# Value projection in three chunks of 128 rows, with a new order of the opening and of the last group

**Trace summary.** One profiled execution on the slowest core, in us unless ns is written; L12 is line 12 of the kernel. 1 busy time (PEld: TensorE's weight loads), 2 busy tenths in 40 slices (PEclk: granted clock), 3 DMA queues, 4 the chain that ended last, 5 costly groups with the idle time before them and its releaser, 6 DMA issues.

```text
span 422.6 us, 7962 instructions
## 1 busy us (share of the span) xinstructions
PE 372.2 (88%) x3026; PEld 286.0 (68%) x3026; DVE 265.8 (63%) x503; ACT 170.5 (40%) x364; POOL 132.5 (31%) x128
## 2 busy tenths in 40 slices
PE   1979999999999999999999998799889999985451
PEld 0668768689779789779789877799844554453230
DVE  1574999715998254999153999922764254227996
ACT  1254545532444331454431355440122212219893
POOL 1101445410443020435020343710251430226875
PEclk9979999999999999999999999899989999995555
DMA  7964004000001000002000002008790000100333
GB/s 224 319 155 98 0 2 172 1 2 2 0 18 54 2 2 0 0 0 70 0 0 0 2 2 101 0 2 327 279 396 3 2 0 2 41 0 19 98 86 109
DMA packets 6562, 27.36 MB, mean 65 GB/s; under 512 B 1158, under 2 KB 1286, under 8 KB 5246
## 3 DMA queue, kind: packets, MB, share of 16 engines
q1 hardware_dynamic: 6526, 26.90, 19.0%
HBM read 23.58 MB, written 3.28 MB: 64 GB/s over the span
## 4 chain that ended last, share of the span: by engine, by line
PE 64%; DVE 24%; issue 6%; ACT 4%; DMA 1%; POOL 0%; DVEq 0%; ACTq 0%; POOLq 0%
PE ps_mm L456 37%; PE ps_mm L800 5%; PE ps_heads L852 3%; PE ps_heads L828 3%; PE ps_heads L588 3%; DVE probs_t L1391 3%; DVE probs_t L1381 3%; DVE kv_arena L1383 2%; PE ps_pv L602 2%; DVE normed L1285 2%; DVE kv_arena L1724 2%; PE ps_heads L574 2%; ACT c_arena L1226 2%; DVE normed L1436 1%; PE ps_pv L814 1%
## 5 line engine op out<-in xcount | busy, mean ns | idle before, releaser
L1784 POOL TENSOR_TENSOR kv_arena<-kv_arena,probs_t 100x720 f32<-100x720 f32 x32 | 45.2, 1413 | 90.0 <-DVE probs_t L1396 88.9
L1010 ACT ACTIVATE kv_arena<-kv_arena 100x720 f32<-100x720 f32 x32 | 25.7, 802 | 64.3 <-DVE kv_arena L1383 64.3
L456 PE MATMUL ps_mm<-c_arena,wkv_arena 128*128 128x360 f32 x128 | 42.2, 471 | 0.0
L1752 POOL TENSOR_TENSOR ctx_l<-c_arena,ctx_h 128x360 fp32r<-128x360 f32 x16 | 14.2, 893 | 76.1 <-ACT ctx_h L988 76.1
L456 PEld LDWEIGHTS ps_mm<-c_arena,wkv_arena 128*128 128x128 f32 x128 | 23.2, 190 | 11.5 <-issue 0.9
L951 ACT ACTIVATE t_arena<-ps_mm,half_gate_b 128x400 f32<-128x400 f32 x16 | 9.5, 593 | 52.9 <-PE ps_mm L456 30.3
L1381 DVE TENSOR_REDUCE probs_t<-ps_heads 100x8 f32<-100x720 f32 x32 | 28.9, 902 | 2.9 <-PE ps_heads L574 2.7
L1019 ACT ACTIVATE kv_arena<-ps_heads 90x800 f32<-90x800 f32 x32 | 26.6, 832 | 9.2 <-PE ps_heads L588 9.1
L588 PE MATMUL ps_heads<-ident,kv_arena 100*90 100x100 f32 x256 | 28.0, 253 | 2.1 <-DVE kv_arena L1383 2.1
L1383 DVE TENSOR_TENSOR kv_arena<-ps_heads,probs_t 100x720 f32<-100x720 f32 x32 | 29.0, 908 | 1.1
L588 PEld LDWEIGHTS ps_heads<-ident,kv_arena 100*90 100x90 f32 x256 | 24.4, 126 | 7.9 <-issue 4.5
(11 more groups left out here) (192 smaller groups left out, 912.7 us busy)
## 6 DMA issues: line engine op xcount, KB each, us to landing
w_arena<-in_d SPq DMA_DIRECT2D x1, 4096.0 KB, 13.4
kv_arena<-in_d SPq DMA_DIRECT2D x1, 4096.0 KB, 14.8
out<-kv_arena SPq DMA_DIRECT2D x16, 200.0 KB
c_arena<-in_ctx_tail SPq DMA_DIRECT2D x4, 720.0 KB, 6.1
x<-in_x SPq DMA_DIRECT2D x1, 2400.0 KB
wkv_arena<-in_wk SPq DMA_DIRECT2D x1, 1024.0 KB, 5.0
a_arena<-in_wq SPq DMA_DIRECT2D x1, 1024.0 KB, 10.3
stage<-in_wv SPq DMA_DIRECT2D x1, 1024.0 KB, 9.6
```

What stands on the lines that cost most here:

```text
L456: mm = pe.matmul(bank[0:rows, 0:cols], lhs, rhs, start=(n == 0), stop=(n == len(mats) - 1))
L1010: act.activation(w, w, ACT.Exp, scale=SCALE).then_inc(raised, 1)
L1752: pool.tensor_tensor(ctx_l[c % 2][:, :, 0:rows], raw, ctx_h[c % 2][:, :, 0:rows].bitcast(F32), ALU.subtract).then_inc(ctx_low_made, 1)
L1784: pool.tensor_tensor(w, w, inv, ALU.mult).then_inc(divided, 1)
```

**Starting point.**

- median of 3 runs: 420.86 us (419.3 to 422.95)
- profiled execution, its time: 424.39 us
- profiled execution, span: 422.6 us
- TensorE (PE) busy: 372.2 us, 88% of the span
- VectorE (DVE) busy: 265.8 us, 63%
- ScalarE (ACT) busy: 170.5 us, 40%
- GpSimd (POOL) busy: 132.5 us, 31%
- chain that ended last: PE 64%, DVE 24%, issue 6%, ACT 4%

**Computes.**

```python
x = rmsnorm(layernorm(x_in), norm_w)
q = x @ wq.T
k = memory @ wk.T
v = memory @ wv.T
attn = softmax(where(mask, q k^T * scale, -inf))
x1 = x_in + sigmoid(x @ wg.T) * ((attn @ v) @ wo.T)
x2 = layernorm(x1)
thought = layer_norm(x2[:, -1, :]) @ agg_w + agg_b
for _ in range(4):
    thought = thought + gelu(layer_norm(thought) @ d1_w + d1_b) @ d2_w + d2_b
gate = sigmoid(x2 @ gate_w + gate_b)
out = x1 + layer_norm(x2 + gate * (thought @ bc_w + bc_b))
```

**Modification.** The values of a group, 360 rows of context, are projected in three chunks of 128 rows: 116, 128 and 116 of them are those of a value, and the rest repeats other rows. `ctx_pieces` lays the pieces of two batches beside each other when ScalarE makes the high part and GpSimd the low part; after the projection `keep_v` copies the rows back to their batches in seven copies instead of four. Pieces start at partitions 0, 32, 64 or 96. The slot of the fourth value tile goes to the attention gate's projections.

In the opening, each batch's variance and root are made by themselves, two key projections instead of three stand ahead of the first transposes of x, the parts of wq are split in pairs, and six warming products are made instead of eight. In the last group the output projection stands ahead of three of the four first feed-forward gates (`gate(0, 1)` to `gate(0, 3)`), two of the statistics of the group before are made later, and two others move into the `thought` steps. `normalise2` is a scalar_tensor_tensor with the root broadcast instead of a tensor_scalar. The diff is cut to its core (of TensorE's `body` only the new order, of the second and the last group, stands there); ScalarE, VectorE and GpSimd follow TensorE's new order.

```diff
-HEAT = 8
+HEAT = 6
...
-        self.v_tiles = len(self.chunks) if full else GB
+        self.v_tiles = 3
...
+        def ctx_pieces(geo, c, split):
+            if geo.full:
+                first, rows = geo.chunks[c]
+                raw = ctx_t[:, 0:KD * M].rearrange("p (k n) -> p k n", k=KD)
+                return [(split[:, :, 0:rows], raw[:, :, first:first + rows])]
+            raw = ctx_t[:, 0:KD * TKEYS].rearrange("p (k n) -> p k n", k=KD)
+            if c == 0:
+                return [(split[:, :, 0:96], raw[:, :, 0:96]), (split[:, :, 96:P], raw[:, :, TAIL + EARLY:TAIL + 96])]
+            if c == 1:
+                return [(split[:, :, :].rearrange("p k (b n) -> p k b n", b=2),
+                         raw[:, :, TAIL:3 * TAIL].rearrange("p k (b n) -> p k b n", b=2)[:, :, :, 0:EARLY])]
+            return [(split[:, :, 0:EARLY].rearrange("p k (b n) -> p k b n", b=2)[:, :, :, LATE:32],
+                     raw[:, :, 0:2 * (32 - LATE)].rearrange("p k (b n) -> p k b n", b=2)),
+                    (split[:, :, 0:EARLY].rearrange("p k (b n) -> p k b n", b=2)[:, :, :, 0:LATE],
+                     raw[:, :, 2 * TAIL:4 * TAIL].rearrange("p k (b n) -> p k b n", b=2)[:, :, :, EARLY:TAIL]),
+                    (split[:, :, EARLY:P], raw[:, :, 3 * TAIL:3 * TAIL + EARLY])]
+        VALUE_ROWS = [[(0, 0, 0, TAIL), (96, 1, EARLY, LATE)],
+                      [(0, 1, 0, EARLY), (64, 2, 0, EARLY)],
+                      [(0, 2, EARLY, LATE), (32, 3, EARLY, LATE), (64, 3, 0, EARLY)]]
+        VALUE_COPIES = 7
+        COPIED = [2, 4, 7]
+        COMPLETE = [1, 3, 5, 7]
...
-            def project_v(geo, i, c, first=0, last=None):
-                _, rows = ctx_tile(geo, c)
+                        [(w_loaded["wk"], 16), (ctx_loaded, 16 * i + 16)], first, last, bank)
+            def project_v(geo, i, c, first=0, last=None, bank=None):
+                rows = geo.chunks[c][1] if geo.full else P
                 high, low = ctx_h[c % 2][:, :, 0:rows], ctx_l[c % 2][:, :, 0:rows]
                 mats = [(t[:, k, :], w[:, k, :]) for k in range(KD)
                         for t, w in ((high, wv_h), (high, wv_l), (low, wv_h))]
-                project("v", geo.v_tiles * i + c + 1, rows, D, mats,
-                        [(low_made["wv"], KD), (ctx_low_made, geo.v_tiles * i + c + 1)], first, last)
...
-                pe.wait_ge(kept["v"], i + 1)
+                pe.wait_ge(kept["v"], VALUE_COPIES * g + COMPLETE[b])
...
-                for m in range(3):
-                    project_k(tail, 0, m)
+                project_k(tail, 0, 0, bank=0)
+                project_k(tail, 0, 1, bank=1)
                 turn_x(0, 0, open_bank[0])
                 turn_x(0, 1, open_bank[1])
-                project_k(tail, 0, 3)
+                project_k(tail, 0, 2, bank=0)
                 turn_x(0, 2, open_bank[2])
                 turn_x(0, 3, open_bank[3])
+                project_k(tail, 0, 3, bank=1)
                 for m in range(KD):
-                    project_q(0, m)
...
                 def body(g, last):
...
+                    pe.wait_ge(mix_kept, GB * g)
+                    project_o(g - 1, 0, 0)
+                    batch_scores(g, 0)
+                    for m in range(1, KD):
+                        project_o(g - 1, m, m % 2)
+                    batch_scores(g, 1)
+                    project_v(tail, g, 0, bank=0)
+                    turn_back(g - 1, 0)
+                    turn_half(g, 0, 0)
+                    project_v(tail, g, 1, 0, 8, bank=1)
+                    turn_half(g, 0, 1)
+                    turn_back(g - 1, 1)
+                    project_v(tail, g, 1, 8, bank=1)
+                    mix_batch(g, 0)
+                    batch_scores(g, 2)
+                    project_v(tail, g, 2, bank=0)
+                    turn_back(g - 1, 2)
+                    turn_half(g, 1, 0)
+                    project_g(g, 0, 0, 8, bank=1)
+                    turn_half(g, 1, 1)
+                    turn_back(g - 1, 3)
+                    project_g(g, 0, 8, bank=1)
+                    mix_batch(g, 1)
...
+                    pe.wait_ge(x1_ready, GB * g)
+                    turn_x2(0, 0)
+                    project_g(g, 3, 0, 4, bank=0)
+                    mix_batch(g, 2)
+                    turn_x2(0, 1)
+                    project_g(g, 3, 4, 9, bank=0)
+                    turn_x2(0, 2)
+                    turn_half(g, 3, 0)
+                    turn_half(g, 3, 1)
+                    project_g(g, 3, 9, bank=0)
+                    turn_x2(0, 3)
+                    mix_batch(g, 3)
+                    gate(0, 0, 0, 6)
+                    turn_x2(1, 0)
+                    gate(0, 0, 6)
+                    pe.wait_ge(mix_kept, GB * g + GB)
+                    for m in range(KD):
+                        project_o(g, m, (m + 1) % 2)
+                        if m < GB - 1:
+                            turn_x2(1, m + 1)
+                    gate(0, 1, 0, 4)
+                    for b, bank in enumerate((ps_pv, ps_pt[:, 0, :], ps_pt[:, 1, :], ps_s[:, 0, :])):
+                        turn_back(g, b, bank)
+                    gate(0, 1, 4)
+                    gate(0, 2)
+                    gate(0, 3)
...
-            for m in range(KD - 1):
-                gate(1, m)
+            gate(1, 0)
+            gate(1, 1)
             turn_thought(0)
+            gate(1, 2, 0, 4)
...
+                for first, b, key, rows in VALUE_ROWS[c]:
+                    act.activation(tail_values[key:key + rows, b, :], bank[first:first + rows, :], ACT.Copy
+                                   ).then_inc(kept["v"], 1)
...
+            def measure_first(b):
+                statistics(0, b)
+                dve.wait_ge(mv_made, b + 1)
+                dve.tensor_scalar(vr[:, b:b + 1], mv[:, b, 1:2], 1.0 + EPS_IN, EPS_LN * EPS_IN, ALU.mult,
+                                  ALU.add).then_inc(first_var_ready, 1)
...
-                dve.tensor_scalar(normed[:, b % 2, :], x[:, bass.ds(i, 1), :].rearrange("p a n -> p (a n)"),
-                                  mean1[:, bass.ds(i, 1)], rstd1[:, bass.ds(i, 1)],
-                                  ALU.subtract, ALU.mult).then_inc(norm2_ready, 1)
+                dve.scalar_tensor_tensor(out=normed[:, b % 2, :], in0=x[:, bass.ds(i, 1), :].rearrange("p a n -> p (a n)"),
+                                         scalar=mean1[:, bass.ds(i, 1)], in1=rstd1[:, bass.ds(i, 1)].to_broadcast([L, D]),
+                                         op0=ALU.subtract, op1=ALU.mult).then_inc(norm2_ready, 1)
...
+                measure_first(0)
+                measure_first(1)
                 normalise(0, 0)
+                measure_first(2)
                 normalise(0, 1)
+                measure_first(3)
                 keep_x(0, 0, open_bank[0])
                 normalise(0, 2)
                 keep_x(0, 1, open_bank[1])
                 normalise(0, 3)
-                for k in range(3):
-                    split_low("wq", k)
+                split_low("wq", 0)
+                split_low("wq", 1)
                 keep_x(0, 2, open_bank[2])
+                keep_x(0, 3, open_bank[3])
+                split_low("wq", 2)
                 split_low("wq", 3)
-                keep_x(0, 3, open_bank[3])
```

More of the change, by code:

```diff
@@ L25 @@
 TAIL = M // 4
+EARLY = 64
+LATE = TAIL - EARLY
 HEAD_ROWS = M - TAIL
@@ L440, in in_parts, with project @@
                         for w, t in ((w_high, t_high), (w_high, t_low), (w_low, t_high))]
-            def project(kind, count, rows, cols, mats, need=(), first=0, last=None):
-                use = len(mm_uses)
-                bank = ps_mm[use % 2]
+            def project(kind, count, rows, cols, mats, need=(), first=0, last=None, bank=None):
+                if bank is None:
+                    bank = turn_of[0] % 2
                 last = len(mats) if last is None else last
                 if first == 0:
-                    if use >= 2:
-                        kind2, count2 = mm_uses[use - 2]
+                    if bank in bank_use:
+                        kind2, count2 = bank_use[bank]
                         pe.wait_ge(kept[kind2], count2)
@@ L455, in project @@
                 for n, (lhs, rhs) in list(enumerate(mats))[first:last]:
-                    mm = pe.matmul(bank[0:rows, 0:cols], lhs, rhs, start=(n == 0), stop=(n == len(mats) - 1))
+                    mm = pe.matmul(ps_mm[bank][0:rows, 0:cols], lhs, rhs, start=(n == 0), stop=(n == len(mats) - 1))
                 if last == len(mats):
                     mm.then_inc(done[kind], 1)
-                    mm_uses.append((kind, count))
+                    bank_use[bank] = (kind, count)
+                    turn_of[0] += 1
             def turn_x(n, b, bank, after=None):
@@ L497, in project_v, with project_o @@
                         for t, w in ((high, wv_h), (high, wv_l), (low, wv_h))]
-                project("v", geo.v_tiles * i + c + 1, rows, D, mats,
```

(173 more changed lines are left out.)

233 lines of the change are left out of this document (109 added, 124 removed).

**After the run.** Slower: a run takes 1.1% more time than it did.

The changed kernel takes 425.91 us (median of 5 runs, 425.1 to 426.7) against 420.86 us before (5 runs in all, 419.3 to 422.95). The ratio is 1.0109, with a 95% interval of 1.0078 to 1.014: the change made the kernel slower by about 1.1%. The profiled execution took 426.7 us, with a span of 424.9 us. The forecast was 405 us.

What follows compares the result with a forecast made beforehand. TensorE was taken to bound most of the span, VectorE the first and last group. Gains of 5.9 + 1 + 4 + 4 + 3.5 = 18.4 us, taken as 16 for new waits, gave 405 us, range 398 to 413.

Steps and rivals of the forecast that it cites:

- putting three gates behind the output projection: Last group: three gates (about 6.6 us) fill store, 2.90 us reload and first thought norm; TensorE becomes the limit; 4 us gain.
- The strongest way named to the other side: ScalarE's extra copies free TensorE's banks later, a few us per group; VectorE keeps outer groups as long; ends at 423 us.
- The value tile: Two middle groups: 128 stationary rows cost what 90 did, one tile (2.93 us) saved in each, 5.9 us gain.
- That ScalarE has room: All groups: ScalarE, like GpSimd, was said to have room for the extra copies; no separate size.
- The first group: First group: one tile saved, but VectorE's 6.90 us pair of normalisations is on the chain; 1 us gain counted.
- The normalisation's new form: Last group: x1's normalisation, up to 3.75 us beside GpSimd's work, might run without that hold-up; about 4 us gain.
- The opening: Start: roots per batch and wq pairs bring first query product 2 us forward; kept clock 1.5 us more; 3.5 us together.

**Why the prediction was wrong.**

**The main cause.** The kernel was forecast at 405 us, 16 us faster, and took 425.91, 5 us slower. The change brought the last group's x 21.8 us forward (299.49 to 277.67 us) and then lost all of it, and 2.3 us more, because the new order made two things later on which the work behind that point depends. First, three of the first four feed-forward gates were put behind the output projection. The 4 MB load of d1 overwrites memory that these gates read, and SyncE asks for d1 ahead of everything else. So the 32 KB reload of the last rows was asked for only at 284.30 us, 6.6 us after its data were ready, and then stood behind d1's 4 MB: it took 11.71 us instead of 2.90. With that one load issued behind the reload the kernel took 4.4 us less (ratio to the kernel before 1.0004 against 1.0109) and the reload 2.9 us. Second, three of the last group's four statistics were moved into the four thought steps, and the roots behind them. VectorE's and GpSimd's queues stood waiting, the third step began 5.4 us later, and its first product ran at low clock (granted 0.51, 6.24 us instead of 3.64), which delayed the fourth: 8.1 us together. With the statistics and roots early again the kernel took 7.2 us less (ratio 0.9938), and with both undone 12.9 us less (414.02 us, ratio 0.9803). So the two account for 12.9 of the 20.9 us between forecast and measurement.

Of the first loss, 15.9 us, the load's new place gave back only 4.4. By the rows, the rest is the arrival of weights, and part of it (4.6 us) is the gates' own work, which only changed its side of that x. Before, d1's 4 MB came during the output projection, and 5 MB (agg and d2) were left to load behind the last x; the last of them landed at 315.6 us, 16.1 us behind it. With both losses undone all 9 MB are left, and they start at 285.36 us, 6.6 us after that x (278.75), behind the gates; the last landed at 309.8 us, 31.1 us behind it, with the first step's second product waiting. With agg and d2 asked for ahead of the gates and d1 last, the weights were in 5.05 us earlier, but the kernel took 417.03 us (ratio 0.9881) and gained nothing on the two edits, since the step's first product then waited for them. So this rest is read from the traces and was not won back by any run.

**The step that failed** was the one that counted 4 us for putting three gates behind the output projection. It saw that they fill the store, the reload and the first norm, and named TensorE as the next limit. It took the reload's 2.90 us over unchanged, and never asked what waits for those gates. The trace before had it: d1 asked for at 286.61 us, when the fourth gate ended, and the reload at 299.51 us, when those 4 MB (13.4 us to landing) were all but in. Nor did TensorE become the limit: it stood idle for 12.3 us. In place of a gain of 4 us this stretch, from the last x to the first step, grew by 15.9 us: 4.6 of them are the last x waiting for the end of the gates, 2.0 the loads that SyncE issues ahead of the reload, and 8.8 the reload.

**What the prediction left out.** The statistics moved into the steps stood in the diff, and got no term in the sum. VectorE had idle time for them in the steps, but what reads their result did not: GpSimd waited 14.43 us for them, with four gate raises (4.77 us) and the root of the next thought behind in its queue. VectorE's next normalisation waited for the same roots with the thought's own statistics behind it, so these began 3.4 us after their input instead of 0.15. By these rows that alone would have cost some 3.2 us, and the raises made it 5.4. The strongest way named to the other side, banks freed late by ScalarE's copies in each group, was not what made the kernel slower: the groups got shorter, though by less than forecast.

**The value tile** was said to take its 12 products off TensorE's path, 2.93 us in each of the two middle groups. That 128 stationary rows cost what 90 did was right: the products of a tile start 0.23 us apart in both kernels. But the middle groups got 1.96 and 1.94 us shorter, 3.9 us where 5.9 were forecast. In the third group the part from the last batch's scores to the next group's first scores lost 2.3 us (37.3 to 35.0), one attention-gate tile of 400 columns, for a gate tile had moved up into the freed slot. The part ahead of it got 0.4 us longer (27.45 to 27.82 us) though it held less: TensorE had bounded all of it before, and after the change VectorE's softmax and ScalarE did, the splits of the context into its high part in three pieces (0.81 us on the chain) and the value copies among it. TensorE's waits for ScalarE ahead of the mixes went from 0.5 us to 3.8 us in the whole run. That ScalarE has room was true by its share, 42%, and not in those places.

**The first group** was counted 1 us and gave 2.3; no run shows why.

**The normalisation's new form** was counted 4 us, on the theory that it would not be held up beside GpSimd. It was (2.26 us, against 0.74 us free). With the old form put back the kernel took the same time (ratio 1.0111) and the longest one of the last group 1.99 us, so the form gave nothing; that the longest one fell from 3.75 us came with the rest of the change.

**The opening** was judged right, only too low: 3.5 us expected, 5.2 us measured. The first query product came at 23.82 us instead of 26.24, with 0.34 us of idle time ahead of it instead of 2.81. The clock was kept, too: in the stretch from 20 to 30 us the granted clock was 1.00 instead of 0.78, that is 2.4 GHz throughout, and the 48 products took 8.99 us instead of 11.79. Two rows of the timeline of the kernel after, the first root and the first query product:

```profile
13.45 0.55 POOL L1886 TENSOR_TENSOR rstd<-vr,minus_half 100x1 f32<-100x1 f32 x1 [11.22 <-DVE vr L1364]
...
23.82 0.42 PE L478 MATMUL ps_mm<-x_h,wq_h 128*128 128x400 f32 x1 [0.34 <-issue]
```

**What stays open.** The value tile and the opening were never put back by themselves, so what they gave is read from the landmarks. How the 10.4 us that the last group gained up to its x divide between the gates moved out of it (5.9 us by the chain), the tile and the later statistics was not taken apart. Nor was an order tried in which the gates leave d1's memory early and the output projection still goes first, so that the weights come early and in the order of their use.

**What to carry to other kernels.**

Before work is moved behind a landmark, list what waits for that work, transfers above all: a gate that ends later also releases its memory later, and a queue that issues in order keeps a 32 KB transfer on the critical path behind a 4 MB one. A small late load should be issued ahead of big ones. Among the big ones, ask which product each of them holds back: a load that lands 5 us earlier gains nothing if the work that waits for it is longer by more. A step that fits into the idle time of its own engine can still be dear, if a queue stands still for its result: follow the result to all its readers, and look at what is queued behind each.

**What was not expected of the hardware.**

A load's place in the queue made it four times as long: the same 32 KB took 2.9 us with nothing ahead of them and 11.7 us with a 4 MB load asked for 1.93 us earlier. And a wait of TensorE was dearer than its own length. With the loads ahead of the gates TensorE stood idle for 10.5 us, the granted clock fell to 0.50 (1.2 GHz), and the 32 products behind it took 5.60 us, not 3.6. After an idle time of 4.94 us in the changed kernel the next 32 took 6.24 us, with a granted clock of 0.51 between 344 and 348 us. In the kernel before, gates filled TensorE's time while the last x was completed and its rows reloaded, and the clock between 296 and 304 us stayed at 1.00.
